# Per-tile statistics in the last group of the first FFN; late normalizations on VectorE, two spreads on GpSimd

**Trace summary.** The page is one execution under the profiler, slowest core; times in us unless marked ns, Lnnn a source line. Parts: engine busy times, 40 slices in busy tenths (PEclk is TensorE's granted clock), DMA queues, the critical chain, the costliest instruction groups (busy, mean ns, idle before and its releaser), DMA issues.

```text
span 2036.7 us, 34588 instructions
## 1 busy us (share of the span) xinstructions
PE 1891.8 (93%) x12395; PEld 1190.0 (58%) x12416; DVE 1379.0 (68%) x2392; ACT 919.2 (45%) x1525; POOL 966.9 (47%) x674
## 2 busy tenths in 40 slices
PE   8888878598839999999999999999999999999999
PEld 6444334376627656575665657566565756656574
DVE  3789999778965665666666566666656666665663
ACT  3577778665634423252342425234242523424250
POOL 0587778554425434352543435254343535434351
PEclk9999999799969999999999999999999999999999
DMA  7153337379990423323132342323224232323211
GB/s 259 62 187 125 124 109 261 98 216 284 288 309 5 76 58 68 97 63 64 58 78 57 65 99 63 64 58 78 56 66 99 63 64 58 78 55 73 71 42 42
DMA packets 283004, 210.63 MB, mean 103 GB/s; under 512 B 193106, under 2 KB 227538, under 8 KB 281043
## 3 DMA queue, kind: packets, MB, share of 16 engines
q1 hardware_dynamic: 282836, 208.35, 37.4%
HBM read 103.97 MB, written 66.56 MB: 84 GB/s over the span
## 4 chain that ended last, share of the span: by engine, by line
PE 77%; DVE 10%; issue 5%; ACT 3%; DMA 2%; POOL 2%; SPq 1%; DVEq 0%; ACTq 0%; POOLq 0%
PE psum L1896 33%; PE psum L1852 28%; PE psum L1759 9%; PE psum L1810 3%; DVE bn L1190 2%; PE psum L1722 1%; PE psum L1801 1%; DVE arena L1347 1%; PE psum L1819 1%; DVE ring L1397 1%; DVE va L1183 1%; POOL arena L664 1%; DVE taps L1319 1%; DVE mv L1177 1%; DVE bn L1355 1%
## 5 line engine op out<-in xcount | busy, mean ns | idle before, releaser
L1896 PE MATMUL psum<-arena 128*128 128x512 f16 x3072 | 668.3, 379 | 0.0
L1852 PE MATMUL psum<-arena 128*128 128x256 f16 x5376 | 599.1, 273 | 38.6 <-DMA arena<-taps 33.3
L1852 PEld LDWEIGHTS psum<-arena 128*128 128x128 f16 x5376 | 525.2, 98 | 115.8 <-issue 39.3
L1896 PEld LDWEIGHTS psum<-arena 128*128 128x128 f16 x3072 | 300.6, 98 | 355.6
L1759 PE MATMUL psum<-m_parts,taps 128*128 128x512 f16 x1536 | 358.7, 390 | 46.3 <-DVE taps L1319 43.4
L779 POOL TENSOR_SCALAR arena<-ring,sc 128x512 f16<-128x512 f32 x192 | 297.9, 1563 | 152.8 <-ACT ring L1033 147.7
L1759 PEld LDWEIGHTS psum<-m_parts,taps 128*128 128x128 f16 x1536 | 151.0, 100 | 227.1 <-issue 67.0
L644 POOL TENSOR_TENSOR va<-va,mhalf 128x4 f32<-128x4 f32 x47 | 48.2, 1025 | 470.5 <-DVE va L1183 470.0
L1047 ACT ACTIVATE ring<-psum 128x256 f32<-128x256 f32 x96 | 36.8, 383 | 353.8 <-PE psum L1852 343.2
L779 POOL TENSOR_SCALAR arena<-spare,sc 128x512 f16<-128x512 f32 x64 | 99.2, 1562 | 182.5 <-ACT spare L1033 180.6
L1617 DVE SCALAR_TENSOR_TENSOR arena<-ring,sc,arena 128x512 f16<-128x512 f32 x192 | 177.7, 926 | 11.8 <-POOL arena L779 11.8
(11 more groups left out here) (192 smaller groups left out, 2438.2 us busy)
## 6 DMA issues: line engine op xcount, KB each, us to landing
arena<-in_x SPq DMA_DIRECT2D x16, 1024.0 KB, 7.3
x_scratch<-arena SPq DMA_DIRECT2D x16, 1024.0 KB, 5.2
taps<-taps_copies SPq DMA_DIRECT2D x64, 256.0 KB, 4.2
y_scratch<-arena SPq DMA_DIRECT2D x32, 512.0 KB, 6.0
arena<-y_scratch SPq DMA_DIRECT2D x15, 1024.0 KB, 6.0
arena<-x_scratch SPq DMA_DIRECT2D x15, 1024.0 KB, 5.5
out<-arena SPq DMA_DIRECT2D x15, 1024.0 KB, 4.4
taps<-taps_copies SPq DMA_DIRECT2D x64, 128.0 KB, 4.3
```

Of the source, the lines that this page charges most:

```text
L1852: last = pe.matmul(chain(p), w1_sb[i][:, a, k, p * P:(p + 1) * P], gt[:, 4 * i + 2 * b + k, :], start=start and n == 0, stop=stop and n == ...
L1896: last = pe.matmul(bank(4 + j % 2), hid[:, a, hc, j * P:(j + 1) * P], w2_sb[:, b, hc, :], start=(p == 0 and not lower and n == 0), stop=(p ...
```

**Timings so far.**

| what | value |
|---|---|
| time, median of 3 runs | 2039.25 us (2038.45 to 2042.88) |
| time of the profiled execution | 2038.47 us |
| span of the profile | 2036.7 us |
| PE busy | 1891.8 us (93%) |
| DVE busy | 1379.0 us (68%) |
| ACT busy | 919.2 us (45%) |
| POOL busy | 966.9 us (47%) |
| mean granted TensorE clock | 0.976 |

**Task.**

```python
x = x + 0.5 * ffn(layernorm(x))          # ffn: fft over channels, sparse complex matrix, ifft, + bias
h = layernorm(x, norm1_w, norm1_b)       # this is what becomes u
h2 = s4d(swapaxes(h, 1, 2), ...)         # causal convolution over time, long decaying kernel, + D * u
x = x + swapaxes(h2, 1, 2)
g = gelu(layernorm(x, norm2_w, norm2_b) @ fc1_w.T + fc1_b)
x = x + g @ fc2_w.T + fc2_b
x = x + 0.5 * ffn(layernorm(x))
```

**Modification.** In the last group (tiles 60 to 63) each tile's statistics are aggregated as soon as it has them, with a power of two columns on GpSimd for each tile. The normalizations of tiles 59 to 63 move from ScalarE to VectorE. The spreads of tiles 59 and 61 move from ScalarE to GpSimd. The memset of the first tap blocks waits for these spreads.

```diff
+        LATE_NORM, POOL_PAIRS = TILES - 5, (TILES - 5, TILES - 3)
...
                 def x1_power():
                     before = Tile(g, quad, q, j, -GT)
-                    if j == 0 and before.real:
+                    if j == 0 and before.real and not is_last(before.g):
...
+                    tile = Tile(g, quad, q, j, -1)
+                    if is_last(tile.g):
+                        pool.wait_ge(x1_var, tile.g + tile.j + 1)
+                        pool.wait_ge(alpha_kept, tile.g)
+                        pool.wait_ge(u_norm, 4 * (tile.g - 1))
+                        first, at = U_RSTDS[tile.q % 2], slice(tile.j, tile.j + 1)
+                        pool.tensor_tensor(va[:, first:first + 2, at], va[:, U_VARS:U_VARS + 2, at],
+                                           mhalf[:, 0:2].unsqueeze(2), ALU.pow).then_inc(x1_rstd, 1)
+
+                def pair_up():
+                    t = Tile(g, quad, q, j, -8)
+                    if t.real and pool_pairs(t.n):
+                        pool.wait_ge(u_low, t.n + 1)
+                        pool.wait_ge(u_paired, t.n)
+                        pool.tensor_copy(u_words(t.n), dense_words(t.j)).then_inc(u_paired, 1)
...
                 if draining:
                     weigh(lambda: None)
+                pair_up()
...
+                else:
+                    pool.wait_ge(u_paired, POOL_PAIRS[-1] + 1)
                 pool.memset(taps[P // 2:P, 2 * half:2 * half + 2, 0:P // 2, :, :]
...
+                if pool_pairs(t.n):
+                    return
+                if isinstance(t.n, int) and pool_pairs(t.n - 1):
+                    act.wait_ge(u_paired, t.n)
                 act.wait_ge(u_low, t.n + 1)
-                act.activation(u_pairs[:, :, :, bass.ds(t.n, 1)],
-                               pairs[t.j % 2].bitcast(F32).rearrange("p (b c o) -> p b c o", b=BLOCKS, o=1),
-                               ACT.Copy).then_inc(u_paired, 1)
+                act.activation(u_words(t.n), dense_words(t.j), ACT.Copy).then_inc(u_paired, 1)
...
-                if t.real and t.j == 0:
-                    act.wait_ge(x1_rstd, t.g + 1)
+                if t.real and t.j == (GT - 1 if is_last(t.g) else 0):
+                    act.wait_ge(x1_rstd, t.g + (GT if is_last(t.g) else 1))
                     act.activation(alpha1[:, bass.ds(4 * t.g, GT)], va[:, U_RSTDS[t.q % 2], :], ACT.Copy)\
                        .then_inc(alpha_kept, 1)
-                if t.real:
+                if t.real and not late_norm(t.n):
                     act.wait_ge(u_coef, t.g + 1)
...
+            def tile_variances(t):
+                dve.wait_ge(u_coef, t.g)
+                dve.wait_ge(x1_bn, t.g + t.j + 1)
+                dve.bn_aggr(mv[:, 1, t.j, :], bn[:, 1, t.j, :]).then_inc(x1_aggr, 1)
+                dve.wait_ge(x1_aggr, t.g + t.j + 1)
+                dve.wait_ge(x1_rstd, t.g)
+                at = slice(t.j, t.j + 1)
+                dve.tensor_scalar(va[:, U_VARS, at], mv[:, 1, at, 1], EPS, None, ALU.add)
+                dve.tensor_scalar(va[:, U_VARS + 1, at], mv[:, 1, at, 1], 1.0 + EPS, EPS * EPS, ALU.mult, ALU.add)\
+                   .then_inc(x1_var, 1)
+
+            def late_normed(t):
+                if not (t.real and late_norm(t.n)):
+                    return
+                rstd, at = U_RSTDS[t.q % 2], slice(t.j, t.j + 1)
+                if is_last(t.g):
+                    dve.wait_ge(x1_rstd, t.g + t.j + 1)
+                    dve.wait_ge(u_norm, 4 * (t.g - 1))
+                    dve.scalar_tensor_tensor(out=ubias[:, t.q % 2, at], in0=mv[:, 1, at, 0], scalar=-1.0,
+                                             in1=va[:, rstd + 1, at], op0=ALU.mult, op1=ALU.mult).then_inc(u_coef, 1)
+                    dve.scalar_tensor_tensor(out=beta1[:, t.n:t.n + 1], in0=mv[:, 1, at, 0], scalar=-1.0,
+                                             in1=va[:, rstd, at], op0=ALU.mult, op1=ALU.mult)
+                    dve.wait_ge(u_coef, t.g + t.j + 1)
+                dve.wait_ge(u_norm, t.n)
+                dve.wait_ge(u_low, t.n - 3)
+                dve.tensor_scalar(uring[:, t.j, :], xbuf[t.q][:, t.j, :], va[:, rstd + 1, at],
+                                  ubias[:, t.q % 2, at], ALU.mult, ALU.add).then_inc(u_norm, 1)
...
+                late_normed(Tile(g, quad, q, j, -5))
                 split = Tile(g, quad, q, j, -7)
...
-                    if before.real:
+                    if before.real and not is_last(before.g):
                         aggregate(1, x1_bn, x1_aggr, before.g)
                         x1_variances(before.g)
...
+                if t.real and is_last(t.g):
+                    tile_variances(t)
             each_tile(dve, slot)
```

More of the change, by code:

```diff
@@ L334, in is_last, with late_norm, pool_pairs, u_words @@
             return isinstance(g, int) and g == GROUPS - 1
+        def late_norm(n):
+            return isinstance(n, int) and n >= LATE_NORM
+        def pool_pairs(n):
+            return isinstance(n, int) and n in POOL_PAIRS
+        def u_words(n):
+            return u_pairs[:, :, :, bass.ds(n, 1)]
+        def dense_words(j):
+            return pairs[j % 2].bitcast(F32).rearrange("p (b c o) -> p b c o", b=BLOCKS, o=1)
         def rows(dram, g):
@@ L1310, in u_coefs @@
                 rstd = U_RSTDS[q % 2]
[L1311 to L1314, removed]
+                first = dve.scalar_tensor_tensor(out=ubias[:, q % 2, :], in0=mv[:, 1, :, 0], scalar=-1.0,
+                                                 in1=va[:, rstd + 1, :], op0=ALU.mult, op1=ALU.mult)
@@ new lines, in u_coefs @@
+                second = dve.scalar_tensor_tensor(out=beta1[:, bass.ds(4 * g, GT)], in0=mv[:, 1, :, 0], scalar=-1.0,
+                                                  in1=va[:, rstd, :], op0=ALU.mult, op1=ALU.mult)
+                (second if isinstance(g, int) and g == GROUPS - 2 else first).then_inc(u_coef, 1)
+            def tile_variances(t):
[8 more added lines that the diff above has]
+                   .then_inc(x1_var, 1)
@@ L1355, in slot @@
                     ins = dve.bn_stats(bn[:, 1, t.j, :], xbuf[t.q][:, t.j, :])
-                    if t.j == GT - 1:
+                    if is_last(t.g):
                         ins.then_inc(x1_bn, 1)
+                    elif t.j == GT - 1:
+                        ins.then_inc(x1_bn, 1)
+                late_normed(Tile(g, quad, q, j, -5))
                 split = Tile(g, quad, q, j, -7)
```

**Outcome.** The edit cost 0.69% of the run time.

The changed kernel takes 2051.9 us (median of 5 runs, 2050.93 to 2057.31) against 2038.87 us (5 runs, 2037.94 to 2042.88): slower, ratio 1.0069, 95% interval 1.0057 to 1.008. The profiled execution took 2053.2 us.

The account below looks back on a forecast made before the run. Only TensorE's 22.37 us gap before the convolution could change, paced by VectorE first, then ScalarE. 3 us won and 1.8 lost were summed to a likeliest gain of 0.8, giving 2038.5 us, range 2035.5 to 2041.5.

Parts of the forecast that it names:

- the only time that could change: TensorE's gap between first FFN and convolution, to 386.13 us: only these 22.37 us, 1.1% of the time, can change.
- a gain had been forecast: End of u before the convolution: a gain of 0 to 2 us, likeliest 0.8.
- The early loss in the drain: First part of the gap, VectorE full: per-tile variances make x1 of tiles 61 to 63 later, 1.8 us lost by slot 64.
- that addition: Addition of b1s of tiles 55 and 56, begun at 358.94: waits for GpSimd's power, starts 1.3 to 1.6 us later.
- The gain behind it: Second part of the gap, ScalarE setting the pace: tile period from 2.59 to about 2.0 us over some five tiles, 3 us won.
- VectorE's 3.78 idle us: VectorE idle from 370 to 380 us: takes five passes and four small sets of statistics and biases, estimated 0.6 us each.
- The price of the five added normalizations: Five passes moved to VectorE in the last tiles of u: put between 0.4 and 0.7 us each.
- The rival case of the prediction: GpSimd's spreads and powers delay its multiplications and VectorE's late passes; period 2.6 us, about 2041 us; no chance of its own.
- The terms of the sum: Within TensorE's gap: 3 us won, 1.8 us lost by slot 64; sum given as 0 to 2 us gain, likeliest 0.8.

**Why the prediction was wrong.**

**It looked at one gap only.** The prediction took the wait of TensorE between the first FFN and the convolution for the only time that could change, and put the result at 2038.5 us. The kernel took 2051.9 us. That step failed: the largest part of the loss, 6.3 of the 14.7 us between the two profiled executions, lies in the second layer (from its first product to the end), where the source was not touched. The cause is where VectorE's code falls into the pieces in which it is fetched. The kernel before with nothing but 31 idle VectorE instructions added, as many as the change adds, took 2048.08 us against 2037.88 us (ratio 1.005, 1.0033 to 1.0066), with the drain unchanged at 33.3 us. (The drain is the stretch from the statistics of tile 59 to the start of the convolution, in which u of the last tiles is finished and TensorE waits.) The changed kernel with 97 more, which makes 128, went back to 2044.01 us and to a second layer of 1430.60 us (1430.54 before, 1436.87 changed). Another 4.8 us were lost in the drain (38.2 us instead of 33.4), where a gain had been forecast: 2.6 of them come back when the statistics of the last group are taken once for the group.

**How a few idle instructions cost that.** The second layer is a loop over pairs of groups, which turns back five times. In the kernel before, a packet of VectorE's code moves 9.5 us ahead of TensorE's branch at the loop's end, among the transposes of z2, the normalized input of the second layer. ScalarE's next high part of z2 then starts 8.0 to 8.1 us ahead of that branch, and the load of y for the next group is issued 2.8 to 2.9 us ahead. Without that packet these are 9.0 us and 3.2 us: the chain is faster. But TensorE's branch needs its own code from memory, and now the load of y is in front of it. In the five turns the code's packet starts 0.4 to 1.7 us ahead of the branch in the kernel before, and 1.2 to 1.5 us behind it in the changed one. The branch takes 5.4 to 5.7 us instead of 3.9 to 4.5 us, and TensorE stands idle 1.8 to 2.1 us instead of 0.5 to 0.9. From branch to branch this costs less than the 1.3 us that a branch grew: the four turns at full clock became 0.6 to 1.1 us longer. The fifth grew by 2.65 us, as the granted clock fell from 2.4 to 1.2 GHz for 3.4 us behind the wait. Two more kernels bear this out: the changed one with only its late normalizations, or only its two spreads, back on ScalarE had long branches in all five turns (26.6 to 27.6 us in sum, as the 27.5 of the changed kernel) and no such fall, and their second layers took 1433.7 and 1433.5 us, 3.2 and 2.9 more than before. The direct test is the changed kernel with only the load of y held back, by 12 idle instructions of SyncE, until 2.3 to 2.5 us ahead of the branch: branches 4.4 to 4.9 us, second layer 1430.91 us, 2043.43 us in all. The Trainium skill, Runtime: NRT & Kernel Launch, section Instruction fetch mechanics, states that a taken branch whose target is not in the engine's window forces a fetch before execution goes on. The trace agrees: 4.09 us in the median of the five taken branches before, 83 ns for the one that is not taken. The same section calls the cost of crossing into the next block mostly hidden. For VectorE itself that may be so; here ScalarE's high part came 0.9 us later in the turns in which VectorE's packet moved among the transposes.

**The early loss in the drain was right in kind and too small.** The prediction said that per-tile variances fall where VectorE is full, and that GpSimd's power, ahead of an addition, makes that addition start 1.3 to 1.6 us later; it started 1.58 us later. It put the loss that comes of it at 1.8 us. Measured was 2.5 us: x1 of tile 63 came 15.34 us after the statistics of tile 59 instead of 12.84. With the statistics of the last group taken by group again and all else changed, the drain was 2.6 us shorter, and x1 of tile 63 was back at 12.83 us.

**The gain behind it was not there.** The prediction counted VectorE's 3.78 idle us between 370 and 380 us as room and expected the period of a tile to fall from 2.59 to 2.0 us, 3 us won. The mean interval between the subtractions of tiles 57 to 63 went from 2.52 to 2.97 us. The price of the five added normalizations, 0.4 to 0.7 us each, held in four of them (0.53 to 0.55 us) and not in the fifth (1.32 us, beside a spread on GpSimd). What failed is that the other passes were taken to keep their length. Much of VectorE's idle time had been the time in which GpSimd multiplied; with the normalizations in it, the two engines' passes overlap, and one addition of 128x512 took 1.63 us instead of 0.69, four subtractions 1.11 to 1.78 us instead of 0.73, and GpSimd's multiplication went from 1.30 to 1.64 us in the mean. With the long normalization these passes of VectorE took 4.3 us more. The Trainium skill, SBUF — State Buffer, section Who interferes with whom, states that a VectorE instruction with two inputs in SBUF contends with a GpSimd instruction that reads SBUF, and the trace agrees: 0.67 to 0.69 us free, up to 1.63 us beside GpSimd. How much of the drain's 4.84 us this contention makes is argued from these lengths, and no run isolates it. The kernel with the statistics by group says what the moves cost together: 35.6 us of drain against 33.4, a loss of 2.2 us in place of the 3 us won. With the normalizations on ScalarE again the drain took 37.5 us, with the spreads there again 37.8 us, against 38.2 us with both moved. The rival case of the prediction, GpSimd holding up VectorE and a period that stays at 2.6 us, is what happened in the drain, and worse; it was priced at 2041 us, and all outcomes over 0.2% slower were given a chance of 0.06. The terms of the sum, 3 us won and 1.8 us lost, make 1.2 us and not the 0.8 us that was used, which doesn't matter beside the misses. The two kernels that had the second layer repaired took 2044.01 and 2043.43 us, 6.1 and 5.5 us above the kernel before on their chips, of which 4.8 us stand in the drain of each.

**What is left.** Of the 14.7 us between the two profiled spans, 4.8 are the drain and 6.3 the second layer. The other 3.6 us lie ahead of tile 59 (2.25) and in the convolution (1.3). The first is within the scatter: that stretch lay between 350.8 and 358.4 us over eight traces whose instructions are the same up to there. Of the convolution's 1.3 us, 0.65 are lost by the start of its thirteenth product with `to_state`, and go with the granted clock. It was 1.2 GHz from the wait on until 3.4 us into the convolution before, and until 5.4 us into it in the changed kernel. Busy time by stretch, before, and then after:

```profile
386.10:389.50 3.40, 3.37 (x8) 1.14 (x9) 1.93 (x3) 0.00 (x0) 1.25 (x2) 0.50 0.62 147
389.50:393.20 3.70, 3.68 (x35) 2.52 (x34) 3.61 (x4) 1.72 (x3) 3.05 (x3) 1.00 0.84 246
```

```profile
393.20:398.60 5.40, 5.38 (x17) 2.02 (x18) 3.85 (x5) 0.70 (x2) 2.89 (x3) 0.50 0.72 183
```

In the kernel with the load of y held back it was 3.3 us, and that product began 6.38 us into the convolution, as before (6.37; 7.02 in the changed kernel). The rest, 0.7 us, is not settled: the convolution took 220.2 to 222.1 us in the seven other kernels and 220.0 before. Why the packet of code makes the transposed products land 0.9 us later was not measured either, only that it does in every one of twelve turns that have it at this place, and in none of the 24 turns without any.

**What to carry to other kernels.**

Idle time of VectorE beside a working GpSimd is not room: ask which engine works in it, and price a pass by rows in which both work (here 1.63 us instead of 0.69). A change that adds or removes instructions shifts the code of its engine in every loop behind it, so compare stretches that the change doesn't touch as well, and repeat an odd result with idle instructions added. Where a long loop turns, the fetch of the branch's code can come behind a large load that was issued just ahead of it: hold the load back until the fetch is under way.

**What the runs showed of the hardware.**

- A taken branch of TensorE's sequencer at the loop over groups takes 3.9 to 6.0 us. It was 4.9 us or less in the three kernels whose first packet of code moved ahead of or at the branch, and 4.7 to 6.0 us in the five where it came behind it, as a 1024 KB load drained: 0.35 us in the issue of that load made 1.3 us in the branch.
- In the five kernels with long turns the gap of TensorE was 1.2 to 2.4 us, and in 5 of their 25 turns the granted clock was 1.2 GHz for the 3.4 us behind it (three in the kernel before with 31 idle instructions, one in the changed kernel, one with statistics by group; gaps of 2.0 to 2.4 us). Six other gaps of 2.0 to 2.2 us had no such fall. In the three kernels with short turns (0.5 to 1.4 us) it never fell there.
- GpSimd's power takes 2.02 us for 128x8 and 0.71 us for 128x2.
